# Routed tokens in pieces of 128, and norm products a step later

## The edit

Each expert's rows are rounded up to pieces of 128 instead of blocks of 256, so that the number of routed blocks that must be provided for falls from 36 to 32. The first 28 take two pieces of the same expert each. The last four are mixed: their two pieces have an expert each, and the up products are made for 128 columns at a time, the activations in two halves with scales of their own. The scales of all pieces no longer come from one VectorE pass for each expert; one row for each piece is picked, set on a diagonal and spread over the partitions by one product with ones, at the step that also brings the table of rows in. The loop over routed blocks on TensorE has 4 blocks in its body and 7 rounds, instead of 6 and 6. In the attention stage two of the norm products of a group stand later in TensorE's order: one behind the router's product, one behind two groups of transposes.

```diff
-    PR = (NTOK * TOPK + NE * (BW - 1)) // BW
+    PR = (NTOK * TOPK + NE * (128 - 1)) // 128 // SUB
+    PM = NE // SUB
+    PP = PR - PM
     NPOS = PS + PR
     NSUB = PR * SUB
...
+        def scale_at(c, i=0, u=0):
+            return slice(0, 1) if c < PA or c >= PA + PR else ds(1 + SUB * (c - PA) + u + 2 * SUB * i, 1)
+
+        def is_mixed(c):
+            return PA + PP <= c < PA + PR
+
+        def halves_of(c):
+            def whole(a):
+                return a
+
+            def first(a):
+                return a.rearrange("p (k s c) -> p k s c", k=HC, s=SUB)[:, :, 0, :]
+
+            def second(a):
+                return a.rearrange("p (k s c) -> p k s c", k=HC, s=SUB)[:, :, 1, :]
+
+            return ((0, first), (1, second)) if is_mixed(c) else ((0, whole),)
+        UNROLL = 4
...
-                    act.activation(act_s[:, n_of(c, r) % 2, :], banks[:, n_of(c, r) % 2, 0:HW_], ACT.Silu,
-                                   scale=bscale[:, 0, ds(c + 2 * i, 1)]).then_inc(silu_ready, 1)
+                    for u, cols in halves_of(c):
+                        last = act.activation(cols(act_s[:, n_of(c, r) % 2, :]), cols(banks[:, n_of(c, r) % 2, 0:HW_]),
+                                              ACT.Silu, scale=bscale[:, 0, scale_at(c, i, u)])
+                    last.then_inc(silu_ready, 1)
...
                         pe.matmul(dst, m_lo[:, at:at + n], xh[:, 0, :], start=False, stop=False)
                         pe.matmul(dst, m_tl[:, at:at + n], xh[:, 1, :], start=False, stop=False)
                         pe.matmul(dst, m_tl[:, at:at + n], xl[:, 1, :], start=False, stop=True).then_inc(qk_full, 1)
-                for u in unit_at(g - 1, 2):
-                    norm(u, 1)
                 if g >= 3:
                     pe.wait_ge(tr_free, TRNO["st", g - 3] + 1)
                     bank = use_bank("gate", g - 3)
@@ -998,6 +1022,8 @@
                         pe.matmul(dst, xsT[:, 0, cols], gw_m, start=True, stop=False)
                         mm = pe.matmul(dst, xsT[0:DT, 1, cols], gw_t[0:DT, :], start=False, stop=True)
                     mm.then_inc(tr_full, 1)
+                for u in unit_at(g - 1, 2):
+                    norm(u, 1)
                 if g < NG:
                     for a in range(2):
                         bank = vc_bank("v", g, a)
@@ -1010,13 +1036,13 @@
                             pe.matmul(dst, xh[:, 1, c0:c0 + T], v_tl, start=False, stop=False)
                             mm = pe.matmul(dst, xl[:, 1, c0:c0 + T], v_tl, start=False, stop=True)
                         mm.then_inc(vc_full, 1)
-                for u in unit_at(g, 0):
-                    norm(u, 1)
                 if g + 1 < NG:
                     xn_transposes(g + 1)
...
                 if 1 <= g <= NG:
                     pe.wait_ge(exp_done, G * g)
                     transposes("p", g - 1, lambda s: prob[0:T, s * T:(s + 1) * T], T)
+                for u in unit_at(g, 0):
+                    norm(u, 1)
...
+            def column_parts(base):
+
+                if type(base) is tuple:
+                    return tuple((base[u], 128 * u, 128) for u in range(SUB))
+                return ((base, 0, BW),)
...
-                        dst = banks[:, 2 * m + n_of(c, r) % 2, k * BW:(k + 1) * BW]
-                        at = base + m * WU + (HC * r + k) * 128
-                        hi = W16[:, ds(at, 128)]
-                        tails = W16[:, ds(at + FI, 128)]
-                        lo = W16[:, ds(at + 2 * FI, 128)]
-                        pe.matmul(dst, hi, xT[:, q, 0, :], start=True, stop=False)
-                        pe.matmul(dst, hi, xT[:, q, 1, :], start=False, stop=False)
-                        pe.matmul(dst, lo, xT[:, q, 0, :], start=False, stop=False)
-                        pe.matmul(dst, tails, xT[:, q, 2, :], start=False, stop=False)
-                        mm = pe.matmul(dst, tails, xT[:, q, 3, :], start=False, stop=True)
+                        for own_base, c0, n in column_parts(base):
+                            dst = banks[:, 2 * m + n_of(c, r) % 2, k * BW + c0:k * BW + c0 + n]
+                            at = own_base + m * WU + (HC * r + k) * 128
+                            hi = W16[:, ds(at, 128)]
+                            tails = W16[:, ds(at + FI, 128)]
+                            lo = W16[:, ds(at + 2 * FI, 128)]
+                            cols = slice(c0, c0 + n)
+                            pe.matmul(dst, hi, xT[:, q, 0, cols], start=True, stop=False)
+                            pe.matmul(dst, hi, xT[:, q, 1, cols], start=False, stop=False)
+                            pe.matmul(dst, lo, xT[:, q, 0, cols], start=False, stop=False)
+                            pe.matmul(dst, tails, xT[:, q, 2, cols], start=False, stop=False)
+                            mm = pe.matmul(dst, tails, xT[:, q, 3, cols], start=False, stop=True)
                 mm.then_inc(gu_full, 1)
...
-                    at = base + 2 * WU + (HC * r + k) * D
-                    hi = W16[:, ds(at, D)]
-                    lo = W16[:, ds(at + IC * D, D)]
                     first, last = r == 0 and k == 0, r == ND - 1 and k == HC - 1
                     for u in range(SUB):
+                        at = (base[u] if type(base) is tuple else base) + 2 * WU + (HC * r + k) * D
+                        hi = W16[:, ds(at, D)]
+                        lo = W16[:, ds(at + IC * D, D)]
...
-                        mm = pe.transpose(banks[:, ID_BANK, k * NSUB:(k + 1) * NSUB],
-                                          idrows[0:NSUB, k:256:2], identf[0:NSUB, 0:NSUB])
-                    mm.then_inc(ids_full, 1)
+                        pe.transpose(banks[:, ID_BANK, k * NSUB:(k + 1) * NSUB],
+                                     idrows[0:NSUB, k:256:2], identf[0:NSUB, 0:NSUB])
+                    pe.wait_ge(diag_ready, 1)
+                    pe.matmul(banks[:, ID_BANK, 2 * NSUB:8 * NSUB], onesf[0:NSUB, :],
+                              diag[0:NSUB, :, :].rearrange("p k s -> p (k s)"), start=True, stop=True).then_inc(ids_full, 1)
...
-            with pe.Fori(0, PR // UNROLL) as j:
+            with pe.Fori(0, PP // UNROLL) as j:
                 i = (UNROLL // 2) * j
-                down = expert_at(PA - 1 + UNROLL * j)
+                down = expert_at(PA - 1, UNROLL * j)
                 for s in range(UNROLL):
-                    up = expert_at(PA + s + UNROLL * j)
+                    up = expert_at(PA + s, UNROLL * j)
                     step(PA + s, i, up, down)
                     down = up
-            step(PA + PR, 0, shared, expert_at(PA + PR - 1))
+            down = expert_at(PA + PP - 1)
+            for c in range(PA + PP, PA + PR):
+                up = tuple(expert_at(c, 0, u) for u in range(SUB))
+                step(c, 0, up, down)
+                down = up
+            step(PA + PR, 0, shared, down)
...
+            def scales_of_pieces():
+
+                one = small[:, 7, :]
+                link(dve.tensor_copy(one, picked[:, 0, :]))
+                link(dve.tensor_tensor(picked, d5[:, :, 0:NE], one.unsqueeze(1).to_broadcast([128, 6, NE]), ALU.mult))
+                link(dve.tensor_reduce(own[:, 0:6], picked, axis=AX.X, op=ALU.add))
+                dve.tensor_tensor(diag[0:NSUB, :, :], identf[0:NSUB, 0:NSUB].unsqueeze(1).to_broadcast([NSUB, 6, NSUB]),
+                                  own[0:NSUB, 0:6].unsqueeze(2).to_broadcast([NSUB, 6, NSUB]), ALU.mult
+                                  ).then_inc(diag_ready, 1)
+
+            def pieces_known():
+
+                dve.wait_ge(ids_full, 1)
+                got = banks[:, ID_BANK, 2 * NSUB:8 * NSUB].rearrange("p (k s) -> p k s", k=6)
+                dve.tensor_copy(btab[:, 2:2 + NSUB], got[:, 5, :])
+                link(dve.tensor_copy(bscale[:, :, 1:1 + NSUB], got[:, 0:5, :]))
+                dve.memset(best[:, 7, 0:1], 0.0).then_inc(btab_ready, 1)
+                dve.tensor_tensor(yscale[:, SUB:], bscale[:, 4, 1:1 + NSUB], banks[:, ID_BANK, NSUB:2 * NSUB], ALU.mult
+                                  ).then_inc(yscale_ready, 1)
+                dve.tensor_copy(ids[:, :], banks[:, ID_BANK, 0:NSUB]).then_inc(ids_ready, 1)
...
-                dve.scalar_tensor_tensor(hlo[:, r, :], act_h[:, q, :], bscale[:, 3, p],
-                                         hhi[:, r, :], ALU.mult, ALU.subtract).then_inc(hlo_ready, 1)
+                for cols, p in parts:
+                    last = dve.scalar_tensor_tensor(cols(hlo[:, r, :]), cols(act_h[:, q, :]), bscale[:, 3, p],
+                                                    cols(hhi[:, r, :]), ALU.mult, ALU.subtract)
+                last.then_inc(hlo_ready, 1)
...
-            third(HEAD, 0, beside=block_experts)
-            for e in range(NE):
-                third(HEAD + (e + 1) // ND, (e + 1) % ND, beside=lambda: block_scales(e))
-            assert (NE + 1) % ND == 0
-            for c in range(HEAD + (NE + 1) // ND, PA):
```

(118 more changed lines are left out.)

34 lines of the change are left out of this document (13 added, 21 removed).

## The program it belongs to

```python
h = concat([tok(x, W_emb, b_emb, pos, cls), txt], axis=1)        # 32 x 114 x 192
h = h + attention(layernorm(h), W_qkv, b_qkv)                    # softmax(q k^T / sqrt(192)) v
f = layernorm(h).reshape(-1, 192)
def expert(f, W1, W2, W3):                                       # 192 -> 768 -> 192
    gate, up = minimum(f @ W1, 10), clip(f @ W3, -10, 10)
    return silu(gate) * up @ W2
scores = sqrt(softplus(f @ gate_w))
_, idx = top_k(scores + gate_bias, 2)
weights = take(scores, idx) / clip(sum(take(scores, idx)), 1e-6)
out = h + expert(f, w1s, w2s, w3s) + sum_k weights[k] * expert(f, w1[idx[k]], w2[idx[k]], w3[idx[k]])
```

## The kernel as it stood

| | before |
|---|---|
| median of 3 runs | 886.28 us |
| the profiled execution's own time | 887.79 us |
| its span | 886.0 us |
| granted TensorE clock, mean | 0.891 |
| PE busy | 712.1 us (80%) |
| DVE busy | 558.0 us (63%) |
| ACT busy | 413.5 us (47%) |
| POOL busy | 430.1 us (49%) |

### One profiled run, no edit

How to read it: one execution, slowest core, us unless ns; L and a number is a source line. 1 busy time by engine, 2 the same in 40 slices (tenths; PEclk the granted TensorE clock), 3 DMA queues, 4 the chain that set the end, 5 groups by cost and what they waited for, 6 DMA issues and landing times. The chain is left out here.

```text
span 886.0 us, 18776 instructions
## 1 busy us (share of the span) xinstructions
PE 712.1 (80%) x6106; PEld 630.5 (71%) x6107; DVE 558.0 (63%) x1140; ACT 413.5 (47%) x714; POOL 430.1 (49%) x425
## 2 busy tenths in 40 slices
PE   3884557777655467799979999999999999999992
PEld 2773445566545356688969989888888888888891
DVE  2336565555567697697747767666666666666671
ACT  2242566665741133344435555555544545444551
POOL 3014344443320478877634555555555555555531
PEclk9986577777865599999989999999999999999996
DMA  8813233444432111345212222222222222222325
GB/s 230 206 38 98 76 94 113 124 135 136 135 99 71 40 25 23 37 49 51 31 37 43 43 43 44 44 41 41 41 41 41 42 45 41 41 41 45 62 24 149
DMA packets 52269, 61.20 MB, mean 69 GB/s; under 512 B 7891, under 2 KB 44575, under 8 KB 52167
## 3 DMA queue, kind: packets, MB, share of 16 engines
q1 hardware_dynamic: 32135, 40.78, 17.0%
q0 software_dynamic: 20096, 19.92, 15.4%
HBM read 42.49 MB, written 20.03 MB: 71 GB/s over the span
## 5 line engine op out<-in xcount | busy, mean ns | idle before, releaser
L605 POOL DMA_INDIRECT acc<-arena x72 | 126.0, 1750 | 134.3 <-DMA acc<-arena 97.1
L1609 DVE SCALAR_TENSOR_TENSOR arena<-arena,bscale 128x512 f16<-128x512 f32 x141 | 106.3, 754 | 129.3 <-ACT arena L842 129.0
L1086 PE MATMUL banks<-arena,W 128*128 128x256 f16 x612 | 168.7, 276 | 21.7 <-DVE arena L1581 14.9
L842 ACT ACTIVATE arena<-arena,bscale 128x512 f16<-128x512 f32 x153 | 110.3, 721 | 158.5 <-DVE arena L1597 158.4
L1087 PE MATMUL banks<-arena,W 128*128 128x256 f16 x612 | 168.6, 275 | 0.0
L1088 PE MATMUL banks<-arena,W 128*128 128x256 f16 x612 | 168.6, 275 | 0.0
L1089 PE MATMUL banks<-arena,W 128*128 128x256 f16 x612 | 168.5, 275 | 0.0
L1090 PE MATMUL banks<-arena,W 128*128 128x256 f16 x612 | 168.3, 275 | 0.0
L1106 PE MATMUL banks<-W,arena 128*128 (+1 forms) x612 | 151.6, 248 | 10.8 <-POOL arena L582 9.1
L833 ACT ACTIVATE arena<-banks,bscale 128x512 f32<-128x512 f32 x153 | 104.6, 684 | 100.9 <-PE banks L1090 100.9
L1108 PE MATMUL banks<-W,arena 128*128 (+1 forms) x612 | 151.6, 248 | 0.0
(11 more groups left out here) (240 smaller groups left out, 1248.6 us busy)
## 6 DMA issues: line engine op xcount, KB each, us to landing
arena<-in_L_ffn_w SPq DMA_DIRECT2D x16, 384.0 KB, 3.5
arena<-in_L_ffn_w SPq DMA_DIRECT2D x32, 192.0 KB, 4.0
arena<-in_L_ffn_w SPq DMA_DIRECT2D x8, 576.0 KB, 5.7
arena<-xrows SPq DMA_DIRECT2D x14, 256.0 KB, 3.1
W<-in_x SPq DMA_DIRECT2D x6, 576.0 KB, 8.9
acc<-arena POOLq DMA_DIRECT2D x15, 192.0 KB
out<-acc SPq DMA_DIRECT2D x1, 2496.0 KB, 10.4
xrows<-arena SPq DMA_DIRECT2D x8, 308.0 KB
```

Source lines behind the costliest of these rows:

```text
L605: pool.indirect_dma_start(out=acc, out_offset=IO(sidx[:, SUB * q + u:SUB * q + u + 1], 0), in_=ysb[:, q, u, :], in_offset=None, compute_op ...
L842: act.activation(hhi[:, r, :], act_h[:, n_of(c, r) % 2, :], ACT.Copy, scale=bscale[:, 3, ds(c + 2 * i, 1)]).then_inc(hhi_ready, 1)
L1086: pe.matmul(dst, hi, xT[:, q, 0, :], start=True, stop=False)
```

## On the chip

Run time went down by 5.1%.

The changed kernel took 841.07 us (median of four runs, 839.54 to 842.17) beside 886.35 us before (884.6 to 887.31): the ratio is 0.949, with a 95% interval of 0.9469 to 0.9511. That is 45.3 us less.

What follows compares the result with a forecast made beforehand. The prediction took TensorE to set the pace in the expert stage. From 886 us it took 43 for dropped blocks, added 5 for mixed blocks and took 5 for the norm products: 843 us, range 831 to 856.

Steps and rivals of the forecast that it cites:

- Four routed blocks fewer save 43 us: Expert stage: routed blocks fall from 36 to 32 at 10.8 us each, limited only by TensorE's stream; 43 us leave the path.
- Mixed blocks cost 5 us together: Four mixed blocks: 60 up products of 256 columns become 120 of 128, giving back about 5 us in all.
- the estimate of 1 to 1.5 us a block: Expected extra time of each mixed block, with weight loads overlapping the products; 5 us together.
- the upper bound of 12 us: Mixed blocks: if weight loads held products at 0.08 us, a block would cost 3 us more, 12 in all.
- Splitting the activations has slack: Mixed blocks: activations split by halves add a few tenths of a us to chains with several us of slack.
- The norm products give 5 us: Attention stage: moving the norm product behind the transposes gains 5 us, from nothing to 12.
- the 26.1 us wait for ScalarE's squares: Attention stage: TensorE's wait ahead of the norm product, during which the transposes could run; estimated gain 5 us.
- The fear that VectorE would get its scales late: Attention stage: later norm products delay VectorE's scales; in the slower case 3 us in each of 8 groups, 24 us more.
- Small VectorE operations beside blocks 4 to 7 are worth nothing: Blocks 4 to 7: fewer small VectorE operations gain about nothing, as TensorE hardly waits there.

## Looking back

### Why the prediction came out right in total, with two of its terms far off

The whole came out at 841.07 us where 843 us was forecast, but two misses of about 7 us stood against each other, and that they did is luck. The main cause of the faster time was foreseen: 32 routed blocks instead of 36, at 10.57 us each, are 42.3 us. Runs confirm it. The kernel before with only the norm products moved took 876.96 us, and the changed kernel with its four mixed blocks treated as whole ones took 833.39 us on the same chip; the 43.6 us between them are the four blocks, the loop over them and the small work of the scales.

**Four routed blocks fewer save 43 us, since TensorE's stream alone limits them: right in size, wrong in the reason.** The blocks before ran at 380.6 / 36 = 10.57 us. TensorE's stream alone takes 9.96 us, as a shared block with nothing to wait for does in both traces. The first nine routed blocks before take 10.0 us, the other 27 take 10.75 us on average, with TensorE waiting for gathered rows (in the first 28 routed blocks 9.1 us in 16 waits before, 8.0 us in 13 after). GpSimd issues gathers and adds of one block in turn and waits for each add, which takes about 4.4 us from issue to issue. Its cycle takes 10.7 us a block and runs with pauses of only 3.2 us in all from its first routed add to the last in the kernel before. So from the tenth routed block on GpSimd sets the pace, and four of its cycles, 42.7 us, went too. This is read from the traces; no run made its cycle shorter. The Trainium skill, "DMA: Bandwidth & Descriptors", in its rules for kernel authors, says that an accumulating DMA beside another access of the same bytes must wait for the earlier one's semaphore. The kernel keeps to that, and the trace shows the adds one behind the other.

**Mixed blocks cost 5 us together: wrong, their stretch costs 12.7 us more.** The step that failed is the estimate of 1 to 1.5 us a block for 120 products of 128 columns; even the upper bound of 12 us was passed by a little. It had weighed the weight load against the columns. Neither sets the pace. With the mixed blocks treated as whole ones their stretch fell from 55.0 to 43.1 us and the kernel took 833.39 us. With the split kept but the weight addresses made constants, which also drops the reading of the expert numbers, it fell to 45.2 us and the kernel took 832.99 us, its products 0.055 us apart. With addresses from registers they were 0.075 us apart, as five products need three new addresses, and each new address put the next load 0.10 to 0.15 us behind the last. At 256 columns five products take 0.55 us and the arithmetic hides behind them; at 128 columns they would take 0.28 us and it doesn't. 120 x 0.075 = 9.0 us against 6.6 us for 60 products of 256 columns is 2.4 us a block, 9.6 us in all.

A second cost was in no term: a mixed block needs two expert numbers, and TensorE's queue reads them one after the other, which held its first product back by 0.7 us once and by 1.2 to 1.3 us three times, 4.4 us in all. The profile puts 3.7 us of this down to VectorE, which had ended 0.5 us before. On the other side the waits of four average whole blocks fall away, 13.6 us for gathered rows and 3.0 us of issue in 36 blocks, so 1.8 us in four. That makes 9.6 + 4.4 - 1.8 = 12.2 of the 12.7 us.

On the kernel's time the mixed blocks cost 8 to 10 us and not 12.7. With whole blocks it took 833.39 us and with constant addresses 832.99 us, no difference beyond the noise: in both, GpSimd's adds follow each other without a pause from 776 us to the end and hold it. A TensorE that is faster still in these blocks would gain nothing there, by this reading.

The Trainium skill, "TensorE: Matmul & The Clock Gate", section "Back-to-back issue gap", gives about 81 ns a product for a sustained stream of weight loads and products at 128 columns, and about 56 ns for the gap of an isolated one. By 81 ns the mixed blocks would cost 4 x (120 x 0.081 - 6.6) = 12.5 us more, an estimate from that page that is near the 12.7 us found, though the measured spacing gives only 9.6 us of them. And the measurement decides otherwise on the reason: the same stream, with a load before each product, ran at 0.055 us as soon as the addresses were constants.

**Splitting the activations has slack: right.** With whole activations the four blocks took 54.9 us instead of 55.0 us.

**The norm products give 5 us: wrong in size and in the wait that it named.** They gave 10 to 12 us: with both moves undone the kernel took 852.9 us, with the moves made alone in the kernel before it took 876.96 us beside 887.24 us. The prediction priced the 26.1 us wait for ScalarE's squares, but 23.0 us of that are still there. What went is the wait of the same product for a PSUM bank that VectorE had not emptied: 9.5 us in six waits before, 0.8 us after, 9.8 us with both moves undone; the wait of the value products for VectorE's scales fell from 10.1 to 5.7 us as well. The move behind the transposes does it alone: with the other one put back the kernel took 840.09 us. The fear that VectorE would get its scales late did not come true.

**Small VectorE operations beside blocks 4 to 7 are worth nothing: right in the end, for another reason.** TensorE did lose time there. Before, the shared blocks 5 and 6 (counted from 0) took 11 us each with VectorE busy for 10.5 us of them; after, they take 10 us. The rows give the stretch and its length, the busy us of PE, PEld, DVE, ACT and POOL, then the granted clock, the DMA share and GB/s; block 5 before, then after:

```profile
374.70:385.80 11.10, 10.41 (x101) 9.07 (x100) 10.53 (x29) 4.96 (x10) 8.97 (x9) 1.00 0.55 48
```

```profile
361.80:371.80 10.00, 10.00 (x103) 9.32 (x102) 7.56 (x11) 5.35 (x9) 8.48 (x7) 1.00 0.44 47
```

Blocks 4 to 7 together took 45.9 us before and 42.2 us after. But all of them stand ahead of the step that needs the table, which GpSimd fills at its own pace, and the wait there grew from 4.8 to 8.3 us: 3.7 us gained, 3.5 us given back.

**The end was not in the sum.** The part behind the last routed block fell from 39.1 to 34.5 us. In the kernel before, the chain that ended last (start us, us, what) is one add behind another from 830 us on; some of it:

```profile
849.50 3.50 DMA acc<-arena
...
853.73 4.63 DMA acc<-arena
...
862.80 1.54 issue
...
868.27 10.69 DMA acc<-arena
```

In the changed kernel it begins at 812 us and holds two routed adds and the first of the last two shared ones:

```profile
813.06 3.76 DMA acc<-arena
...
817.55 3.31 DMA acc<-arena
...
820.87 0.74 ACT arena L845 x2
...
821.92 10.14 DMA acc<-arena
```

GpSimd was behind at the end, and is less so now: the shared add at 821.9 us waits for ScalarE's copy (L845), while the last routed add had landed at 820.9 us. The slower mixed blocks are part of the reason: there GpSimd has pauses (15.1 us in three waits) and catches up. The tail was 36.3 us with whole blocks in their place and 36.6 us with constant addresses. That explains about 2 us of 4.6. Another 1.9 us are pieces of the chain before that are longer than their likes, an add of 4.63 us where most take 3.4 to 3.7 us and an issue of 1.54 us where the others take 0.69 to 0.78 us; why they are is open.

The sum as it should have been: 886 - 42.3 + 12.7 - 12.4 - 4.6 gives 839.4 us, beside a span of 838.9 us.

### What to carry to other kernels

Before a product is narrowed, count how many new weight addresses from registers stand between products: here they were hidden under 256 columns and set the pace at 128. Count too how many numbers the engine has to read into registers ahead of it. Before a block is priced by one engine, look whether another engine's cycle runs beside it without a pause, since that one may set the pace. In an engine's order, put a product that waits for a bank in rotation behind the work that needs no such bank; look which wait ends last for it, not which is the largest in the list. And ask of each stage how far ahead the next meeting point with a slower engine lies, since time won ahead of it is only won up to there.

### What the runs showed that I had not expected

- A stream of products of 128 columns, each with a weight load recorded at 0.10 us before it, runs at 0.055 us a product with constant addresses and at 0.075 us with addresses from registers; the address arithmetic shows as operations of 46 ns in the queue of the weight loads.
- Reading one expert number into a register takes 0.65 us of the weight-load queue. Two readings held TensorE for 1.2 to 1.3 us a block, and the profile shows this as a wait for VectorE's product.
- GpSimd's cycle of two adds and two gathers, 10.7 us a block, sets the pace of the later routed blocks, though TensorE is the engine that is busy for 96% of that stretch (364.34 of 380.6 us).
- The start of the feed-forward stage moved by 12.4 us for the places of two single-column products a group in TensorE's order, of which one carries it, and the largest wait in the list (26.1 us) hardly changed.
